# A selective-scan block on one Trainium2 core: TensorE's work for the next tile spread over its steps, and zero products added behind the scans

## Chip, cores, metric

The program runs on one core of a Trainium2 chip. The metric is the device time of one execution in microseconds (us), lower is better.

## What is computed

Eight images of 64x64 positions and 96 channels pass a Mamba-like layer and then a linear attention and a quantized feed-forward layer. Most of the time goes to the selective scan of the first layer, over K = 4 directions, D = 192 inner channels and 16 states, along 4096 positions:

```
def step(h, inp):
    ul, dl, Bl, Cl = inp
    dA = jnp.exp(dl[..., None] * A)
    h = dA * h + (dl * ul)[..., None] * Bl[:, :, None, :]
    y = jnp.einsum('bkdn,bkn->bkd', h, Cl)
    return (h, y)
...
x_dbl = jnp.einsum('bkdl,kcd->bkcl', xs, x_proj_w)      # delta's 6 rows, B's 16, C's 16
delta = jax.nn.softplus(dts + dt_proj_b[None, :, :, None])
return y + xs * Dk[None, :, :, None]
```

The four directions are: along rows, along columns, and both reversed. Their outputs are added up, normalized, gated and projected. The change touches the scan alone.

## The kernel before, in words

Every engine has its own hand-written program, and semaphores with counted values tie them together. For each image the scan stage goes through 16 **tiles** (4 directions of 4 tiles, 1024 positions each; `tiles`). A tile has U = 24 **units**: units 0 to 15 are the 16 states of the first 128 channels, units 16 to 23 hold the other 64 channels, two states to a unit in the two halves of the partitions. In directions 0 and 2 a tile is contiguous in the buffers `xa`, `xb`, `y0`, `y1`. In directions 1 and 3 `tile_of` (L344) reads them with a stride of 64 elements.

Work of one unit u in a tile:
- ScalarE computes the decay exp(delta*A) (`decay`, L849) into a ring of 3 buffers, or for every fourth unit (u % 4 == 2, `is_p`) into PSUM.
- TensorE spreads row u of B over the partitions into PSUM (`spread_b`, L560: two bf16 matmuls, L567), and VectorE multiplies it by delta*x (`mult`, L1139, L1145). For the `is_p` units GpSimd makes this product instead, from a row that a DMA spread (`new_state`, L1361, L1369).
- VectorE runs the scan (`scan`, L1147, L1163).
- GpSimd multiplies the state by C's row (`product`, L1353, L1359), which a DMA spread.
- TensorE adds the product to y in PSUM (`sum_y`, L580: float32, L592 for units 0 to 15, L594 with `fold` for 16 to 23), in the step 4 or 5 after the unit's own (`summed_at`, L98). A float32 matmul of 512 columns is two MATMUL instructions in the trace, so one unit's sum is four of them.

VectorE's order in a tile (L1167 to L1182) is, for a = 0, 4, ... 20: mult a, mult a+1, scan a, scan a+1, mult a+3, scan a+2, scan a+3. Between these stand `low` (L1112, L1115) behind scan 11, which completes the next tile's `stack`, and `finish_delta` (L1118, L1127) ahead of scan 18 and at the tile's end. `low` has both inputs in SBUF (`rest` and `stack`); the other instructions of VectorE in the tile have at most one there.

TensorE's order (L603 to L638): step v starts with the spread of unit v+3 (v % 4 == 0) or v+2 (v % 4 of 2 or 3), which waits for scan v because it reuses its PSUM banks; then come the sums that are due. Beside the steps, TensorE prepares the next tile: `project` behind step 4 (x_proj, four float32 matmuls, L532 and L534), `project_dt` for delta's first half behind step 12 and for its second half behind step 18 (L548, L549, bf16). `earlier_y` (L571, L577: two float32 matmuls a half) starts y's accumulation with what earlier directions left; it stands ahead of the first sum of units 0 and 16 (so in steps 5 and 21).

ScalarE's order (L893 to L914) has, beside the decays of unit v+2, `take_y` behind y's last sum, the copies of the last state to `carry` (`keep_states`, L864, L869), and for the next tile `take_projection` at v = 6, `middle` at v = 8 (L825: rounds `rest` for `stack`), `softplus` at v = 14 and v = 19. GpSimd's order (L1372 to L1385): product v, then at v = 7 `rests` (L1329, L1331: the remainder of the bf16 rounding, from which `middle` and `low` are made), at v = 18 and 23 `delta_x` (L1342); and `new_state` of unit v+3 where that is an `is_p` unit, so `new_state` 10 behind product 7 and `new_state` 14 behind product 11. SyncE's queue loads B's and C's rows in the order of the units; the load of C for unit u waits until unit u-8 has been summed (L443).

Between the scan stages of two images lie the norm, the gate, the attention and the feed-forward layer, which the change leaves alone.

## Time and profile before

| | us |
|---|---|
| median of 3 runs | 13555.56 |
| lowest and highest run | 13552.48, 13592.16 |
| the profiled execution: its time | 13562.66 |
| its span in the trace | 13560.5 |
| TensorE's mean granted clock in it | 0.869 |

"Busy" of an engine sums its instructions. In the timelines, neighbouring instructions of one line are merged: "x4" is four of them, and the second number is the time from the first's start to the last's end; in brackets stands the engine's idle time before them and what ended it.
### The profile page before, as it was taken

To read this page: it belongs to the slowest core of one execution; us is meant where nothing else is said; L and a number is where in the kernel's file an instruction comes from. 1 tells how busy PE (TensorE), PEld (TensorE's weight loads), DVE (VectorE), ACT (ScalarE), POOL (GpSimd) and SP (SyncE) were. 2 spreads that over 40 slices of the span, in tenths; PEclk is the share of its full clock that TensorE was granted. 3 is DMA by queue.
4 is the path that set the end of the run, shared out by engine and by line. 5 is a ranking of instruction groups with operands and counts; after the bars stand their busy time and mean duration, and the time that the engine had idled before them with its cause. 6 is when DMAs were issued, how large, how long until landed. Compare 5 with 4: busy or idle time off the path is not lost.

```text
span 13560.5 us, 105836 instructions
## 1 busy us (share of the span) xinstructions
PE 11123.4 (82%) x26416; PEld 4046.0 (30%) x26416; DVE 11462.3 (85%) x7614; ACT 5595.9 (41%) x6947; POOL 10054.9 (74%) x4420
## 2 busy tenths in 40 slices
PE   6888888888788887888878888788887888878887
PEld 2222332223322233222332223322232222422223
DVE  7898788987889878898788987889878898788986
ACT  3444344443444434444344443444434444344443
POOL 4888558885588855888558885688846888478884
PEclk8888888888888888898888888889888898888887
DMA  3555436554355543565436653456534565345652
GB/s 108 179 179 175 133 104 180 179 177 125 108 178 180 177 123 111 177 183 174 120 117 183 178 179 109 126 178 186 174 101 136 177 181 176 96 145 178 181 176 84
DMA packets 587163, 2078.44 MB, mean 153 GB/s; under 512 B 86860, under 2 KB 87404, under 8 KB 583334
## 3 DMA queue, kind: packets, MB, share of 16 engines
q1 hardware_dynamic: 586502, 2071.12, 50.5%
q8 instruction: 233, 3.82, 0.1%
q14 instruction: 428, 3.51, 0.1%
HBM read 2041.42 MB, written 29.36 MB: 153 GB/s over the span
## 4 chain that ended last, share of the span: by engine, by line
PE 38%; DVE 28%; issue 26%; ACT 6%; DVEq 1%; POOL 1%; DMA 0%; SPq 0%; ACTq 0%; POOLq 0%
DVE work L1163 17%; PE ps L592 10%; DVE ps L1145 5%; PE ps L577 4%; PE ps L567 4%; PE ps L594 4%; ACT ps L858 3%; PE ps L534 3%; PE ps L532 3%; DVE ps L1105 2%; PE ps L677 1%; PE ps L676 1%; PE ps L548 1%; ACT y L877 1%; PE ps L661 1%
## 5 line engine op out<-in xcount | busy, mean ns | idle before, releaser
L1359 POOL TENSOR_TENSOR work<-work 128x1024 f32<-128x1024 f32 x3072 | 7268.4, 2386 | 1349.2 <-DVE work L1163 1320.6
L592 PE MATMUL ps<-work,ident 128*128 128x512 f32 x8192 | 4287.4, 658 | 0.0
L1163 DVE TENSOR_TENSOR_SCAN work<-work,carry,ps 128x1024 f32<-128x1024 f32 x1728 | 3975.2, 2328 | 2.8
L1145 DVE TENSOR_TENSOR ps<-both,ps 128x1024 f32<-128x1024 f32 x2304 | 2765.5, 1216 | 843.8 <-PE ps L567 826.7
L567 PE MATMUL ps<-stack,sel_b 96*128 96x512 bf16 x4608 | 1548.2, 421 | 1956.3 <-DVE work L1163 1922.0
L862 ACT ACTIVATE work<-both,a_neg 128x1024 f32<-128x1024 f32 x2304 | 2604.9, 1144 | 504.1 <-DVE work L1163 478.4
L858 ACT ACTIVATE ps<-both,a_neg 128x1024 f32<-128x1024 f32 x768 | 857.9, 1117 | 3772.6 <-DVE work L1163 3772.3
L592 PEld LDWEIGHTS ps<-work,ident 128*128 128x128 f32 x8192 | 1737.9, 213 | 1797.8 <-issue 1550.1
L594 PE MATMUL ps<-work,fold 128*64 128x512 f32 x4096 | 2044.2, 636 | 0.0
L1369 POOL TENSOR_TENSOR work<-both,work 128x1024 f32<-128x1024 f32 x768 | 1803.5, 2348 | 6.1 <-POOL both L1342 3.3
L1163 DVE TENSOR_TENSOR_SCAN work<-ps,carry,work 128x1024 f32<-128x1024 f32 x576 | 1353.0, 2349 | 176.1 <-ACT carry L869 120.0
L567 PEld LDWEIGHTS ps<-stack,sel_b 96*128 96x128 bf16 x4608 | 314.1, 100 | 3846.1 <-DVE work L1163 3341.7
L1395 POOL CAST work<-work 128x512 fp8e5<-128x512 f16 x192 | 116.7, 645 | 1722.6 <-DVE work L1296 1718.5
L1163 DVE TENSOR_TENSOR_SCAN work<-work,ps 128x1024 f32<-128x1024 f32 x576 | 1289.7, 2266 | 1.0
L877 ACT COPY y<-ps 128x1024 f32<-128x1024 f32 (+1 forms) x256 | 375.4, 1466 | 1297.2 <-PE ps L594 866.7
L594 PEld LDWEIGHTS ps<-work,fold 128*64 128x64 f32 x4096 | 526.1, 143 | 1264.8 <-issue 1063.1
L577 PE MATMUL ps<-y,ident 128*128 128x512 f32 (+1 forms) x768 | 608.1, 923 | 129.6 <-ACT y L877 129.6
L835 ACT ACTIVATE dt<-ps 128x1024 f32<-128x1024 f32 x256 | 261.0, 1020 | 765.7 <-PE ps L549 765.7
L1105 DVE SCALAR_TENSOR_TENSOR ps<-work,taps,ps 128x504 f32<-128x504 f32 (+2 forms) x640 | 462.7, 725 | 116.0 <-PE ps L516 52.8
L1331 POOL TENSOR_TENSOR dt<-proj,stack 108x1024 f32<-108x1024 f32 x128 | 272.8, 2132 | 322.8 <-ACT stack L823 322.4
L1163 DVE TENSOR_TENSOR_SCAN work<-ps,work 128x1024 f32<-128x1024 f32 x192 | 439.4, 2289 | 76.2 <-ACT carry L869 42.6
L511 PE MATMUL ps<-padded,wconv 96*128 96x512 f32 x1024 | 491.4, 625 | 1.4 <-ACT xb L805 1.4
(155 smaller groups left out, 8378.3 us busy)
## 6 DMA issues: line engine op xcount, KB each, us to landing
work<-bc SPq DMA_DIRECT2D x2560, 512.0 KB, 4.2
work<-bc SPq DMA_DIRECT2D x2560, 256.0 KB, 5.7
bc<-proj SPq DMA_DIRECT2D x128, 128.0 KB, 4.6
both<-in_x SPq DMA_DIRECT2D x8, 1536.0 KB, 9.6
work<-in_x SPq DMA_DIRECT2D x8, 1536.0 KB, 6.4
out<-y SPq DMA_DIRECT2D x8, 1536.0 KB, 5.1
y<-in_conv_w SPq DMA_DIRECT2D x1, 864.0 KB
sel_b<-in_sel_b SPq DMA_DIRECT2D x1, 576.0 KB
```

What stands on the lines that cost most here:

```text
L567: m = pe.matmul(bank(2 * x_pair(u) + q), sel_b[:, u, :], stack[0:96, tile.s % 2, q * T:(q + 1) * T], start=True, stop=True)
L577: pe.matmul(ps[rows, YB + q, :], w_, tile_of(buf, rows, tile.k, tile.pos, q, 2), start=True, stop=False)
L592: m = pe.matmul(bank(YB + q), ident[:, :], p, start=False, stop=(u == U0 - 1))
L594: m = pe.matmul(ps[0:DH, YB + q, :], fold[:, :], p, start=False, stop=(u == U - 1))
L858: act.activation(pair(2 * x_pair(u)), src, ACT.Exp, scale=scale).then_inc(dp_ready, 1)
L862: act.activation(da[:, v_index(u) % DR, :], src, ACT.Exp, scale=scale).then_inc(da_ready, 1)
L877: act.copy(tile_of(y1 if half else y0, rows, tile.k, tile.pos), shaped(pair(YB, DH if half else P), tile.k)).then_inc(y_taken, 1)
L1105: dve.scalar_tensor_tensor(out=dst, in0=src, scalar=taps[:, t, tap:tap + 1], in1=dst, op0=ALU.mult, op1=ALU.add).then_inc(conv_tap, 1)
L1145: dve.tensor_tensor(x_, du[:, half_of(u), :], x_, ALU.mult).then_inc(mult_done, 1)
L1163: dve.tensor_tensor_scan(scan_order(h[:, u % HR, :], tile.k), scan_order(decay, tile.k), scan_order(new, tile.k), 0.0 if tile.first else c ...
L1359: pool.tensor_tensor(c_, h[:, u % HR, :], c_, ALU.mult).then_inc(p_done, 1)
L1369: pool.tensor_tensor(x_, du[:, half_of(u), :], x_, ALU.mult).then_inc(xp_ready, 1)
```

## The change

- `project` is cut in four pieces of one float32 matmul: piece 0 behind step 0, piece 1 behind step 2, pieces 2 and 3 behind step 4. `project_dt`'s first half is cut in two, behind steps 12 and 13; its second half moves from step 18 to step 20.
- `earlier_y` no longer starts the accumulation (the first sum does) but is added in between: for the first half behind steps 8 and 10, for the second behind step 22 and behind step 1 of the next tile.
- `add_zeros` puts, in front of those pieces, three matmuls behind steps v % 4 == 1 and four behind v % 4 == 3. They multiply a zero matrix `zerob` (bf16, 96 rows) by 512 columns of `sel_b` and add the result to y's bank. None stand where the step's sum is of unit 15 or 23 (steps 3 and 19). That is 34 a tile.
- ScalarE copies the carried states ahead of the decays and not behind them; `middle` moves from v = 8 to 9, the second `softplus` from 19 to 22. GpSimd's `rests` moves from behind product 7 to behind product 8.
- One more memset at the start clears `zerob`.

```diff
@@ -133,6 +133,7 @@
         ident = sb("ident", [P, P])
         identb = sb("identb", [P, P], BF16)
+        zerob = sb("zerob", [96, P], BF16)
         gavg = sb("gavg", [C, C])
         sel_b = sb("sel_b", [96, U, P], BF16)
         fold = sb("fold", [P, DH])
@@ -520,39 +521,48 @@
             group_stats(0)
             conv(0, range(16))
-            def project(m, tile):
-                if tile.s == 0:
+            def project(m, tile, pieces):
+                if 0 not in pieces:
+                    pass
+                elif tile.s == 0:
                     pe.wait_ge(conv_act, m * PER["conv_act"] + 16)
                     pe.wait_ge(in_copied, m * PER["in_copied"] + 16)
                 else:
                     pe.wait_ge(delta_ready, m * PER["delta_ready"] + tile.s * 2)
-                for q in range(2):
-                    pe.matmul(bank(MB + q), wx0[:, tile.k, :], tile_of(xa, slice(0, P), tile.k, tile.pos, q, 2),
-                              start=True, stop=False)
-                    mm = pe.matmul(bank(MB + q), wx1[:, tile.k, :],
-                                   tile_of(xb, slice(0, DH), tile.k, tile.pos, q, 2), start=False, stop=True)
-                mm.then_inc(proj_ready, 1)
-            def project_dt(m, tile, half):
-                if half == 0:
+                for piece in pieces:
+                    q = piece // 2
+                    if piece % 2 == 0:
+                        pe.matmul(bank(MB + q), wx0[:, tile.k, :],
+                                  tile_of(xa, slice(0, P), tile.k, tile.pos, q, 2), start=True, stop=False)
+                    else:
+                        mm = pe.matmul(bank(MB + q), wx1[:, tile.k, :],
+                                       tile_of(xb, slice(0, DH), tile.k, tile.pos, q, 2), start=False, stop=True)
+                if 3 in pieces:
+                    mm.then_inc(proj_ready, 1)
+            def project_dt(m, tile, half, parts):
+                if 0 not in parts:
+                    pass
+                elif half == 0:
                     pe.wait_ge(stack_ready, m * PER["stack_ready"] + tile.s + 1)
                 else:
                     pe.wait_ge(delta_ready, m * PER["delta_ready"] + tile.s * 2 + 1)
                 rows, cols = slice(96, 96 + NDT), slice(half * P, (half + 1) * P)
-                for q in range(2):
+                for q in parts:
                     src = stack[rows, tile.s % 2, q * T:(q + 1) * T]
                     pe.matmul(bank(MB + q), wdt1[rows, tile.k, cols], src, start=True, stop=False)
                     mm = pe.matmul(bank(MB + q), wdt2[rows, tile.k, cols], src, start=False, stop=True)
-                mm.then_inc(dt_ready, 1)
-            project(0, start)
-            project_dt(0, start, 0)
-            project_dt(0, start, 1)
+                if 1 in parts:
+                    mm.then_inc(dt_ready, 1)
+            project(0, start, range(4))
+            project_dt(0, start, 0, range(2))
+            project_dt(0, start, 1, range(2))
             def image(b, more):
@@ -568,14 +578,13 @@
                                       stack[0:96, tile.s % 2, q * T:(q + 1) * T], start=True, stop=True)
                     m.then_inc(b_ready, 1)
-                def earlier_y(tile, half):
+                def earlier_y(tile, half, q):
                     rows = slice(0, DH) if half else slice(0, P)
                     buf, w_ = ((xb if half else xa, dskip[rows, half, rows]) if tile.k == 0
                                else (y1 if half else y0, ident[rows, rows]))
-                    for q in range(2):
-                        pe.matmul(ps[rows, YB + q, :], w_, tile_of(buf, rows, tile.k, tile.pos, q, 2),
-                                  start=True, stop=False)
+                    pe.matmul(ps[rows, YB + q, :], w_, tile_of(buf, rows, tile.k, tile.pos, q, 2),
+                              start=False, stop=False)
                 def sum_y(tile, u, parts):
@@ -583,15 +592,13 @@
                     if u in (0, U0) and 0 in parts:
                         if tile.s * 2 + half > 0:
                             pe.wait_ge(y_taken, b * PER["y_taken"] + tile.s * 2 + half)
-                        pe.sem_inc(passed, 1)
-                        earlier_y(tile, half)
                     pe.wait_ge(p_done, b * PER["p_done"] + tile.s * U + u + 1)
                     for q in parts:
                         p = cp[:, u % CR, q * T:(q + 1) * T]
                         if half == 0:
-                            m = pe.matmul(bank(YB + q), ident[:, :], p, start=False, stop=(u == U0 - 1))
+                            m = pe.matmul(bank(YB + q), ident[:, :], p, start=(u == 0), stop=(u == U0 - 1))
                         else:
-                            m = pe.matmul(ps[0:DH, YB + q, :], fold[:, :], p, start=False, stop=(u == U - 1))
+                            m = pe.matmul(ps[0:DH, YB + q, :], fold[:, :], p, start=(u == U0), stop=(u == U - 1))
                     if 1 in parts:
                         m.then_inc(y_summed, 1)
@@ -599,6 +606,17 @@
                     due = [unit(v - lag) for lag in (5, 4)]
                     return [(t, u) for t, u in due if t is not None and summed_at(u) - u == v - t.s * U - u]
+                def add_zeros(v):
+                    for lag in (5, 4):
+                        _, un = unit(v - lag)
+                        if un is not None and summed_at(un) == un + lag and un not in (U0 - 1, U - 1):
+                            n = DH if half_of(un) else P
+                            for _ in range((0, 3, 0, 4)[v % 4]):
+                                pe.matmul(ps[0:n, YB, :], zerob[:, 0:n],
+                                          sel_b[:, 0:4, :].rearrange("p u n -> p (u n)"), start=False, stop=False)
+                            return
                 def step(v):
@@ -625,17 +643,29 @@
                 spread_b(start, 1, None)
                 for tile in tiles:
                     nxt = tiles[tile.s + 1] if tile.s + 1 < TILES else None
+                    prv = tiles[tile.s - 1] if tile.s else None
                     for v in range(U):
                         step(tile.s * U + v)
+                        add_zeros(tile.s * U + v)
+                        if prv is not None and v == 1:
+                            earlier_y(prv, 1, 1)
                         if nxt is not None:
+                            if v in (0, 2):
+                                project(b, nxt, (v // 2,))
                             if v == 4:
-                                project(b, nxt)
-                            if v == 12:
-                                project_dt(b, nxt, 0)
-                            if v == 18:
-                                project_dt(b, nxt, 1)
+                                project(b, nxt, (2, 3))
+                            if v in (12, 13):
+                                project_dt(b, nxt, 0, (v - 12,))
+                            if v == 20:
+                                project_dt(b, nxt, 1, range(2))
+                        if v in (8, 10):
+                            earlier_y(tile, 0, (v - 8) // 2)
+                        if v == 22:
+                            earlier_y(tile, 1, 0)
                 for v in range(UNITS, UNITS + 4):
                     step(v)
+                    if v == UNITS + 1:
+                        earlier_y(tiles[-1], 1, 1)
                 pe.wait_ge(y_taken, b * PER["y_taken"] + 2 * TILES)
@@ -757,9 +787,9 @@
                                           start=(m_ == 0), stop=(m_ == HM - 1))
                     m.then_inc(f2_ready, 1)
                 if more:
-                    project(b + 1, start)
-                    project_dt(b + 1, start, 0)
-                    project_dt(b + 1, start, 1)
+                    project(b + 1, start, range(4))
+                    project_dt(b + 1, start, 0, range(2))
+                    project_dt(b + 1, start, 1, range(2))
                     pe.wait_ge(f_rounded, b * PER["f_rounded"] + 8)
@@ -898,19 +928,19 @@
                             take_y(prv, 1)
                         if v == 20:
                             take_y(tile, 0)
-                        decays(tile.s * U + v + 2)
                         if v % 2 == 0:
                             t, u = unit(tile.s * U + v - 2)
                             if t is not None:
                                 keep_states(t, u)
+                        decays(tile.s * U + v + 2)
                         if nxt is not None:
                             if v == 6:
                                 take_projection(b, nxt)
-                            if v == 8:
+                            if v == 9:
                                 middle(b, nxt)
                             if v == 14:
                                 softplus(b, nxt, 0)
-                            if v == 19:
+                            if v == 22:
                                 softplus(b, nxt, 1)
                 take_y(tiles[-1], 1)
@@ -1048,6 +1078,7 @@
             step(dve.tensor_scalar(wdt_b[96:96 + NDT, :], mid, wdt_mask[:, 1:2], None, ALU.mult))
             step(dve.memset(xn[:, :, :], 0.0))
             step(dve.memset(ones_d[:, :], 1.0 / D))
+            step(dve.memset(zerob[:, :], 0.0))
             step(dve.memset(eps[:, :], 1e-5))
             step(dve.memset(proj[96:P, :], 1.0))
             step(dve.tensor_reduce(dsum[:, :], ds[:, :, :], AX_X, ALU.add))
@@ -1374,7 +1405,7 @@
                     for v in range(U):
                         product(tile, v)
                         if nxt is not None:
-                            if v == 7:
+                            if v == 8:
                                 rests(b, nxt)
                             if v == 18:
                                 delta_x(b, nxt, 0)
@@ -1405,7 +1436,7 @@
 N_LOADS = 29
-N_SETUP = 7 + 7 + 8 + 8
+N_SETUP = 7 + 7 + 8 + 8 + 1
 def kernel(**a):
```

## Rows read from the trace of the kernel before

**Rows 1.** The page, part 1: busy time, share of the span, instructions.
```profile
PE 11123.4 (82%) x26416; PEld 4046.0 (30%) x26416; DVE 11462.3 (85%) x7614; ACT 5595.9 (41%) x6947; POOL 10054.9 (74%) x4420
```
**Rows 2.** Stretch: length, busy us (x) by engine, PEclk, DMA, GB/s; 15 tiles of image 2.
```profile
1861.70:3188.30 1326.60, 1086.52 (x2317) 355.24 (x2318) 1191.02 (x676) 565.70 (x653) 1162.77 (x495) 0.88 0.59 177
```
**Rows 3.** The same view of three single tiles, from first scan to first scan.
```profile
1950.02:2032.94 82.92, 70.14 (x157) 23.40 (x156) 78.89 (x47) 37.29 (x46) 77.36 (x34) 0.90 0.64 192
2650.96:2739.90 88.94, 69.17 (x157) 23.45 (x156) 83.54 (x46) 37.28 (x46) 76.48 (x34) 0.90 0.60 179
2386.07:2475.00 88.93, 75.65 (x157) 23.77 (x156) 78.80 (x47) 38.79 (x46) 78.34 (x34) 0.88 0.61 179
```
**Rows 4.** Waits, whole span: who for whom, us in total, times, longest.
```profile
DVE ps L1145 <- PE ps L567: 826.7, 394, 6.8
...
DVE work L1163 <- ACT carry L869: 162.6, 467, 2.4
```
**Rows 5.** Timeline of VectorE in the contiguous tile that starts at 2650.96.
```profile
2661.39 2.33 DVE L1145 TENSOR_TENSOR ps<-both,ps 128x1024 f32<-128x1024 f32 x2
...
2674.76 2.52 DVE L1145 TENSOR_TENSOR ps<-both,ps 128x1024 f32<-128x1024 f32 x2 [0.60 <-PE ps L567]
...
2687.76 5.96 DVE L1115 TENSOR_TENSOR stack<-dt,stack 38x1024 bf16<-38x1024 f32 x1
...
2708.30 2.52 DVE L1145 TENSOR_TENSOR ps<-both,ps 128x1024 f32<-128x1024 f32 x2 [1.62 <-PE ps L567]
...
2724.94 1.23 DVE L1145 TENSOR_TENSOR ps<-both,ps 128x1024 f32<-128x1024 f32 x1 [1.77 <-PE ps L567]
```
**Rows 6.** Timeline of VectorE in the strided tile that starts at 2386.07.
```profile
2415.34 2.52 DVE L1145 TENSOR_TENSOR ps<-both,ps 128x1024 f32<-128x1024 f32 x2 [6.06 <-PE ps L567]
```
**Rows 7.** VectorE's waits in direction 1 (4 tiles, 2211.5 to 2564.6).
```profile
DVE ps L1145 <- PE ps L567: 32.5, 17, 6.4
```
**Rows 8.** Timeline of GpSimd in the tile of rows 5.
```profile
2676.64 2.15 POOL L1331 TENSOR_TENSOR dt<-proj,stack 108x1024 f32<-108x1024 f32 x1
2678.73 2.37 POOL L1369 TENSOR_TENSOR work<-both,work 128x1024 f32<-128x1024 f32 x1
2681.04 9.30 POOL L1359 TENSOR_TENSOR work<-work 128x1024 f32<-128x1024 f32 x4
2690.29 2.35 POOL L1369 TENSOR_TENSOR work<-both,work 128x1024 f32<-128x1024 f32 x1
```
**Rows 9.** VectorE in the tile that starts at 1950.02.
```profile
1987.31 1.34 DVE L1115 TENSOR_TENSOR stack<-dt,stack 38x1024 bf16<-38x1024 f32 x1
```
**Rows 10.** GpSimd in the tile of rows 9.
```profile
1980.61 10.26 POOL L1359 TENSOR_TENSOR work<-work 128x1024 f32<-128x1024 f32 x4
```
**Rows 11.** Groups by line: count, busy us, mean ns.
```profile
L1115 DVE TENSOR_TENSOR stack<-dt,stack 38x1024 bf16<-38x1024 f32 x128 | 291.8, 2279 | 110.7 <-ACT stack L828 107.0
```
**Rows 12.** Timeline of TensorE in the tile of rows 5.
```profile
2653.89 5.36 PE L594 MATMUL ps<-work,fold 128*64 128x512 f32 x12
2659.30 0.60 PE L567 MATMUL ps<-stack,sel_b 96*128 96x512 bf16 x2
...
2698.55 1.03 PE L567 MATMUL ps<-stack,sel_b 96*128 96x512 bf16 x2 [6.66 <-DVE work L1163]
...
2704.03 0.38 PE L548 MATMUL ps<-stack,padded 26*128 26x512 bf16 x1
2704.25 0.37 PE L549 MATMUL ps<-stack,padded 26*128 26x512 bf16 x1
...
2719.87 0.60 PE L567 MATMUL ps<-stack,sel_b 96*128 96x512 bf16 x2 [2.70 <-DVE work L1163]
```
**Rows 13.** Timeline of TensorE in the tile of rows 6.
```profile
2401.60 1.88 PE L532 MATMUL ps<-xa,wx 128*128 128x512 f32 x2
...
2409.19 3.79 PE L577 MATMUL ps<-y,ident 128*128 128x512 f32 x4
```
**Rows 14.** Granted clock in two stretches (columns as in rows 2).
```profile
2401.60:2406.30 4.70, 4.70 (x7) 0.78 (x5) 4.46 (x3) 3.66 (x6) 4.64 (x2) 1.00 0.55 188
2698.60:2703.40 4.80, 4.80 (x7) 2.10 (x8) 4.56 (x3) 2.37 (x4) 4.64 (x2) 0.51 0.00 0
```

## The prediction

> **What bounds the kernel now.** I read the page first, then the stretch of the scans, single tiles, the waits, and last the engines' timelines side by side. VectorE is busy 85% of the span, TensorE 82%, GpSimd 74% [rows 1]. Inside the scans VectorE and GpSimd are close together: 1191 and 1163 us of 1326.6 for 15 tiles, so a tile takes 88.4 us and both have some 78 to 79 us of work in it [rows 2]. No engine is the bound alone; the tile is a ring in which each waits for the others. VectorE waits most for the spread of B on TensorE, 826.7 us in all [rows 4]. A tile can do with 82.9 us; others take 88.9 [rows 3].
>
> The timelines tell why, and there are two different causes. **In a strided tile** one wait of 6.06 us ahead of mult 8 [rows 6]: the spread stands in TensorE's order behind `project` and `earlier_y`. Four of their instructions take 3.79 us, 0.95 each [rows 13], against 5.36 / 12 = 0.45 of a contiguous one [rows 12], and they do so at a granted clock of 1.00 [rows 14]: there it is the strided reading that costs, not the clock. **In the contiguous tile** the same wait is 0.60 us, and another thing costs more: `low` takes 5.96 us [rows 5] where it takes 1.34 in the tile of 82.9 us [rows 9]. GpSimd's rows explain both. In the slow case `rests`, `new_state` 10, products 8 to 11 and `new_state` 14 run without a gap from 2676.64 to 2692.6 [rows 8], and `low`, started at 2687.76, ends at 2693.72, one bare `low` behind them. In the quick case GpSimd's four products take 10.26 us and not 9.30 [rows 10]: there `low` went first and product 11 stood for 1 us. Product 10 ended 0.2 us behind `low`'s start in both tiles; it is a race for something that both need, decided by whether product 11 is ready when product 10 ends. `low`'s mean of 2.28 us [rows 11] says that some 128 x (2.28 - 1.31) / 4.65 = 27 of 128 lose it now.
>
> **The change, part by part**, against the profiled execution's 13562.66 us, which is 7 above the median of the runs. I number stretches of four units, a = 0 to a = 20; a stretch without a wait is about 12.5 us.
>
> *Stretch a = 4.* `project` loses two pieces and `earlier_y` leaves altogether. In a strided tile what stays ahead of the spread of unit 8 is 4 x 0.95 + a sum of 1.8 + zeros, some 6.5 us within the 5.8 us between scans 4 and 6, and the spread has 1.5 us of slack. The 6.06 us wait goes, and with its refill (mult pairs of 2.52 and not 2.33 [rows 5]) that is -6.3. In a contiguous tile the 0.60 goes, -0.8.
>
> *Stretch a = 0.* It takes up what was moved, and it has the least room: with units 19 to 23 of the previous tile to be summed, the 12 matmuls of steps 0 and 1 run from 2653.89 right up to the spread at 2659.30 [rows 12]. Now stand ahead of that spread a piece of `project` (0.86), three zero products and a piece of `earlier_y` (0.86). A bf16 matmul comes every 0.22 us (2704.03 to 2704.25 [rows 12]), so the zeros are 0.65; together 2.4 us, of which 1.5 is cover (the mult started at 2661.39 [rows 5]): +0.9. Behind the spread follow a sum's half and the second piece, so the next spread is late by 0.9 again: **+1.8 contiguous**. Strided, each of the three pieces costs 1.0 more: two of them ahead of the first spread, one ahead of the second: **+4.6**, nearly all that was won at a = 4.
>
> *ScalarE.* The carried copy no longer stands behind the decay, so the 0.24 us in front of the `is_p` scans (162.6 us in 467 waits [rows 4]) falls to about 0.14, since the decay in front ends at about the same time. Six a tile: -0.6. `middle` and the second `softplus` are later but in time: `middle` ends some 1.3 us ahead of `low`, `softplus` 1 us ahead of `finish_delta`; if that cover goes, each microsecond of it lands on VectorE.
>
> *Stretches a = 16 and 20.* `project_dt` is taken out from between the spreads of unit 20 and 21. The contiguous tile waits 1.77 us there [rows 5]. TensorE had idled 2.70 us before [rows 12], after which matmuls ran at half clock. Three zeros leave 2.0 us of it, so the clock will still fall at times. I take -1.2 contiguous, and -1.6 strided, where direction 1 has 32.5 / 4 = 8.1 us of such waits a tile [rows 7], 2.0 beside the big one.
>
> *GpSimd, and what is late next.* `rests` moved behind product 8 changes the order of GpSimd's instructions between product 7 and 11, not their sum: 11.3 us from the start of product 7 to that of product 10, in a row. VectorE, without its waits at mult 8 and at scan 10, now needs 0.9 us less from scan 7 to `low`. So at `low`'s start product 10 has 0.22 + 0.9 = 1.1 us to go, product 11 is ready behind it and `new_state` 14 behind that. **`low` then loses the race in every tile**, in the strided ones too, where the 6 us wait had given GpSimd time to catch up. It takes 1.1 + 2.32 + 2.32 + 1.12 = 6.9 us: +0.9 on the contiguous tile of rows 5, +5.6 on a strided one. The bounds of this term are 0 (it gets in at once) and 5.6; the rows with product 10 still at work are nearest, and they say 5.96.
>
> *Stretch a = 12.* A stalled VectorE starves TensorE: 6.66 us idle, then half clock, 0.51, for the next 4.8 us [rows 12, 14], and the spread of unit 16 comes 1.62 us late [rows 5]. With zeros in the way that is 2.1: +0.5 contiguous, +2.1 strided.
>
> *The zeros themselves.* 34 x 0.22 = 7.4 us a tile at full clock, twice that at half. Most lies in TensorE's waits for scans (it has 13 to 20 us idle in a tile [rows 3]); what lies on the path is counted above. A zero memset at the start is nothing beside 13.5 ms. SyncE's load of C for unit 11 waits for the sum of unit 3, which stands behind a piece of `earlier_y` now, 0.9 to 1.9 us later; GpSimd's lateness hides that.
>
> *Sum.* Contiguous: 88.9 - 0.8 - 0.6 - 1.2 + 1.8 + 0.9 + 0.5 = **89.5**. Strided: 88.9 - 6.3 - 0.6 - 1.6 + 4.6 + 5.6 + 2.1 = **92.7**. Eight and seven of these make 1365 us an image where rows 2 has 1326.6: +38, times 8 images = +306 on 13562.66, less 7: **13860 us**. The terms of a = 0, `low` and a = 12 are worth 1.5 us a tile either way together: 13580 to 14060.
>
> **A rule against this reading.** `low` stands through two whole GpSimd instructions that started after it had [rows 5, 8]. The Trainium skill (SBUF — State Buffer, "Who interferes with whom") says that a VectorE instruction with two SBUF inputs contends with a GpSimd instruction that reads SBUF, and that whoever issues first holds the shared ports for the whole instruction. By that rule `low` should wait for product 10 alone, and the time would be that of rival 2.
>
> **Rivals.**
> 1. *`low` gets in (chance 0.23, faster).* If VectorE is held up by 0.9 us anywhere between scans 7 and 11, or if C's load for unit 11 is so late that GpSimd pauses, product 10 ends in time. For it: at present 101 of 128 get in. Against it: the stall that made room is what the change removes. Each tile loses the 5.6 and the 2.1 of above, and pays up to 0.3: 82.1 and 85.3. Per image 1254 us, -72.7, times 8 = -582: **12975 us**.
> 2. *The ports change hands at the end of product 10 (0.09, faster).* `low` takes 1.1 + 1.2 = 2.3, and a = 12 waits 0.3: 83.1 and 86.3, 1269 us an image, -462: **13095 us**.
> 3. *TensorE becomes the bound (0.08, slower still).* If after `low`'s stall the half clock outlasts a = 12, zeros and spread pieces cost double through a = 16 and 20: 3 us a tile more, 15 x 3 x 8 = 360: **14220 us**.
>
> That the zeros don't hold the clock at all is within the first case: they lie then where they cost least, and the half clock stays where rows 14 has it.
>
> **Numbers.** The forecast has 0.60, of which 0.06 lies within 0.3% of before (13515 to 13596), about what a measurement of this kernel can tell from no change. Faster: 0.23 + 0.09 = 0.32. Slower: 0.54 + 0.08 = 0.62. Signs are mixed, so the range must reach to rival 1: 12900 to 14060; the likeliest case's own is 13580 to 14060.
>
> **What would show it.** Right: L1115's mean near 6.8 us; no wait of 6 us ahead of mult 8; waits ahead of mults 4 and 5 of 1.8 us together, 4.6 in strided tiles; GpSimd without a gap from product 7 to `new_state` 14, then idle for over 6 us; PEclk 0.5 behind it. Wrong: L1115's mean at 1.3 (rival 1) or 2.3 (rival 2); mults 4 and 5 without a wait, which would mean that steps 0 to 2 have more room than I counted; a PEclk of 1.00 through whole tiles.

## The result and the profile after

The changed kernel takes 14340.15 us (median of 4 runs, 14333.25 to 14374.43) where the kernel before takes 13565.38 (4 runs): the ratio is 1.0573, 95% interval 1.0549 to 1.0598. It is slower by 5.7%. The forecast was 13860 with a range of 12900 to 14060: the direction was right, the size was not.

Where the time went, from starts of scans in the two traces (spans 14337.3 and 13560.5, so 776.8 us to explain): the first 15 tiles of an image take 1413.6 us on the mean of eight images, before 1327.0, which makes 8 x 86.6 = 693; the last tile 4.6 us more, 37; what lies behind the last image's scans 46 us more; the other stretches between the scans of two images take 283.5 us in both. Those 46 us are no work of the scan: they come from a state of TensorE's clock that other kernels here show too (last section).

The stretch view of the same places as [rows 2, 3]: 15 tiles of image 2, the contiguous tile that was [rows 5]'s, and the strided one of [rows 6].
```profile
1948.76:3363.45 1414.69, 1187.05 (x2817) 391.55 (x2818) 1262.26 (x676) 563.69 (x654) 1150.36 (x495) 0.90 0.55 166
2793.05:2885.75 92.70, 75.62 (x191) 25.54 (x190) 84.41 (x46) 37.16 (x46) 76.87 (x34) 0.92 0.57 172
2513.29:2609.11 95.82, 82.79 (x191) 26.54 (x190) 84.53 (x47) 38.77 (x46) 77.81 (x34) 0.91 0.58 166
```
The granted clock rose by 0.02, TensorE's busy time too, and every one of the 120 tiles got longer, by 0.7 us or more. The groups by line, against [rows 11]:
```profile
L1146 DVE TENSOR_TENSOR stack<-dt,stack 38x1024 bf16<-38x1024 f32 x128 | 834.5, 6520 | 110.7 <-ACT stack L858 106.9
L617 PE MATMUL ps<-sel_b,zerob 96*128 96x512 bf16 x4328 | 1156.3, 382 | 0.0
```
VectorE's waits in the changed kernel, against [rows 4] (us in total, times, longest):
```profile
DVE ps L1176 <- PE ps L577: 1119.2, 618, 4.5
...
DVE work L1194 <- ACT carry L899: 71.8, 300, 0.4
```
`low` (L1146 now) takes 6.5 us and not 2.3 on the mean: the 120 inside scan stages are all long, the eight ahead of them take 1.2. The longest wait for a spread fell from 6.8 to 4.5 us, but there are 618 waits in place of 394, and their sum rose from 826.7 to 1119.2 us. VectorE's timeline in the contiguous tile:
```profile
2805.89 1.23 DVE L1176 TENSOR_TENSOR ps<-both,ps 128x1024 f32<-128x1024 f32 x1 [2.30 <-PE ps L577]
2808.48 1.23 DVE L1176 TENSOR_TENSOR ps<-both,ps 128x1024 f32<-128x1024 f32 x1 [1.36 <-PE ps L577]
...
2820.06 2.34 DVE L1176 TENSOR_TENSOR ps<-both,ps 128x1024 f32<-128x1024 f32 x2
...
2828.24 2.35 DVE L1194 TENSOR_TENSOR_SCAN work<-ps,carry,work 128x1024 f32<-128x1024 f32 x1 [0.24 <-ACT ps L888]
...
2832.86 6.83 DVE L1146 TENSOR_TENSOR stack<-dt,stack 38x1024 bf16<-38x1024 f32 x1
```
Mult 8 (2820.06) waits for nothing now, mults 4 and 5 (2805.89, 2808.48) wait 3.7 us together, and `low` takes 6.83. GpSimd beside it:
```profile
2822.63 2.34 POOL L1400 TENSOR_TENSOR work<-both,work 128x1024 f32<-128x1024 f32 x1
2824.95 2.34 POOL L1390 TENSOR_TENSOR work<-work 128x1024 f32<-128x1024 f32 x1
2827.25 2.12 POOL L1362 TENSOR_TENSOR dt<-proj,stack 108x1024 f32<-108x1024 f32 x1
2829.34 6.97 POOL L1390 TENSOR_TENSOR work<-work 128x1024 f32<-128x1024 f32 x3
2836.27 2.34 POOL L1400 TENSOR_TENSOR work<-both,work 128x1024 f32<-128x1024 f32 x1
2844.54 4.66 POOL L1390 TENSOR_TENSOR work<-work 128x1024 f32<-128x1024 f32 x2 [5.93 <-DVE work L1194]
```
Products 9 to 11 start at 2829.34 and then 2.3 apart, so product 11 starts 1.1 us behind `low`'s start; `low` ends 1.1 us after `new_state` 14 (2836.27 + 2.3). TensorE around the tile's start, which is where the forecast fell short:
```profile
2787.19 1.83 PE L601 MATMUL ps<-work,fold 128*64 128x512 f32 x2
2788.95 1.97 PE L586 MATMUL ps<-y,ident 64*64 64x512 f32 x2
2790.84 1.03 PE L577 MATMUL ps<-stack,sel_b 96*128 96x512 bf16 x2
2791.81 3.96 PE L601 MATMUL ps<-work,fold 128*64 128x512 f32 x6
2795.60 1.03 PE L617 MATMUL ps<-sel_b,zerob 96*64 96x512 bf16 x4
2796.56 0.61 PE L577 MATMUL ps<-stack,sel_b 96*128 96x512 bf16 x2
```
And the stretch view of the time just ahead (its columns are those of [rows 2], the granted clock the third from the end):
```profile
2786.80:2793.50 6.70, 6.70 (x10) 1.12 (x9) 5.81 (x5) 2.74 (x4) 6.70 (x4) 0.54 0.04 15
```
Scan 0 is done at 2795.3 (the tile starts at 2793.05), but the spread that waits for it comes at 2796.56: steps 22 and 23 ran at half clock, 0.54 in this stretch (one float32 matmul, two instructions, in 1.83 us and not 1.07), behind them stand four zero products, and the backlog goes into stretch a = 0, which has the least room.

### The profile page after: what moved, and what is told of

Same layout as the page of the kernel before. It is cut to its first block, busy times and chain, and to the rows that moved or that the text cites. A ratio compares the mean times of both kernels' runs of the same rounds, so it can differ in the third digit from the quotient of the medians.

```text
span 14337.3 us, 114485 instructions
## 1 busy us (share of the span) xinstructions
PE 12082.0 (84%) x30744; PEld 4380.4 (31%) x30744; DVE 12028.1 (84%) x7615; ACT 5585.3 (39%) x6947; POOL 9965.3 (70%) x4420
## 4 chain that ended last, share of the span: by engine, by line
PE 45%; DVE 25%; issue 23%; ACT 4%; DVEq 1%; POOL 1%; SPq 0%; DMA 0%; ACTq 0%; POOLq 0%
DVE work L1194 17%; PE ps L601 11%; PE ps L599 10%; PE ps L577 6%; DVE ps L1176 4%; PE ps L586 3%; ACT ps L888 3%; PE ps L617 2%; PE ps L540 2%; PE ps L537 2%; DVE ps L1136 2%; PE ps L512 1%; PE ps L707 1%; PE ps L706 1%; DVE stack L1146 1%
## 5 line engine op out<-in xcount | busy, mean ns | idle before, releaser
L1390 POOL TENSOR_TENSOR work<-work 128x1024 f32<-128x1024 f32 x3072 | 7172.9, 2355 | 2172.9 <-DVE work L1194 2079.4
L599 PE MATMUL ps<-work,ident 128*128 128x512 f32 x8192 | 4214.5, 645 | 4.3 <-ACT y L907 4.3
L1176 DVE TENSOR_TENSOR ps<-both,ps 128x1024 f32<-128x1024 f32 x2304 | 2779.5, 1218 | 1137.0 <-PE ps L577 1119.2
L599 PEld LDWEIGHTS ps<-work,ident 128*128 128x128 f32 x8192 | 1688.3, 209 | 1848.5 <-issue 1621.4
L601 PE MATMUL ps<-work,fold 128*64 128x512 f32 x4096 | 2187.1, 667 | 5.3 <-ACT y L907 4.5
L617 PE MATMUL ps<-sel_b,zerob 96*128 96x512 bf16 x4328 | 1156.3, 382 | 0.0
L1146 DVE TENSOR_TENSOR stack<-dt,stack 38x1024 bf16<-38x1024 f32 x128 | 834.5, 6520 | 110.7 <-ACT stack L858 106.9
L617 PEld LDWEIGHTS ps<-sel_b,zerob 96*128 96x128 bf16 x4328 | 443.5, 102 | 996.5 <-issue 790.9
L586 PE MATMUL ps<-y,ident 128*128 128x512 f32 (+1 forms) x768 | 649.1, 933 | 0.0
```

The lines of the kernel that those rows point to most:

```text
L586: pe.matmul(ps[rows, YB + q, :], w_, tile_of(buf, rows, tile.k, tile.pos, q, 2), start=False, stop=False)
L599: m = pe.matmul(bank(YB + q), ident[:, :], p, start=(u == 0), stop=(u == U0 - 1))
L601: m = pe.matmul(ps[0:DH, YB + q, :], fold[:, :], p, start=(u == U0), stop=(u == U - 1))
L617: pe.matmul(ps[0:n, YB, :], zerob[:, 0:n], sel_b[:, 0:4, :].rearrange("p u n -> p (u n)"), start=False, stop=False)
L1146: dve.tensor_tensor(stack[rows, tile.s % 2, :], rest[rows, :], stack[rows, tile.s % 2, :], ALU.subtract).then_inc(stack_ready, 1)
L1176: dve.tensor_tensor(x_, du[:, half_of(u), :], x_, ALU.mult).then_inc(mult_done, 1)
```

## Experiments

All gaps below are means over the 120 tiles that have a next one, from the start of scan u to that of scan u+1. A gap without a wait is 4.46 us behind scans 3, 7, 15 and 19. "Lost" counts the tiles in which `low` takes over 4 us. Ratios are to the kernel before measured beside each run (13533 to 13546 us). The expectations name their theories by letters, and a letter can mean another thing in another run. In e1 and e3, A is that the loss is `low`, held off by GpSimd; B is that GpSimd has no time to spare, so that a pause for `low` only comes back later.

**e1 and e3: let `low` go first.** Both take the kernel (changed, before) and add:
```diff
                     for v in range(U):
+                        if v == 11 and nxt is not None:
+                            pool.wait_ge(stack_ready, b * PER["stack_ready"] + nxt.s + 1)
+                            pool.sem_inc(passed, 1)
                         product(tile, v)
```

> The changed kernel, but GpSimd waits for the next tile's stack (low's result) ahead of product 11. Theory A (low loses the race for the SBUF ports in every tile, and half clock behind it makes the spread of unit 16 late): low's mean falls from 6.5 to about 2.3 us, the gap from scan 15 to scan 16 from 7.3 to 4.6, together 7 us a tile, 14340 - 7 x 120 = 13500. Theory B (GpSimd is itself at its limit, so a pause for low only comes back later): low's mean falls too, but the tile gets 3 us shorter at most, 13980.

> The kernel before with the same wait of GpSimd ahead of product 11. Theory A: the 27 calls of low that lose the race cost 4.65 us each and up to 2 us behind them, so 13565 - 180 = 13385, and L1115's mean is 1.3 to 1.4 us. Theory B: every tile pays for the pause, +1 us x 93 - 125 = same or 0.3% slower.

e1: 13513.18 us, ratio to before 0.9994 (0.9980 to 1.0007). e3: 13387.21, 0.9892 (0.9875 to 0.9908). Both times lie within 15 us of theory A. In e1 a part of that is luck: the gap behind scan 15 was to fall to 4.6 and fell to 6.12, and 45 us come from the clock's state behind the last image (209.6 us there in e1, 254.8 in the changed kernel). VectorE's timeline in e1, at the same tile:
```profile
2684.85 2.22 DVE L1146 TENSOR_TENSOR stack<-dt,stack 38x1024 bf16<-38x1024 f32 x1
2687.10 2.36 DVE L1176 TENSOR_TENSOR ps<-both,ps 128x1024 f32<-128x1024 f32 x2
```
And GpSimd's in e1:
```profile
2681.31 4.67 POOL L1390 TENSOR_TENSOR work<-work 128x1024 f32<-128x1024 f32 x2
2687.32 2.35 POOL L1390 TENSOR_TENSOR work<-work 128x1024 f32<-128x1024 f32 x1 [1.34 <-DVE stack L1146]
```
`low` waits for product 10 alone (1.1 us) and runs. The gap behind scan 11 falls from 11.63 to 7.07, that behind scan 15 from 7.25 to 6.12. One wait on GpSimd takes 6.5 us off a tile (94.24 to 87.75), 779 us in 120 tiles, and gives back the whole loss: without the race, the rest of the change is worth nothing, neither way. In e3 the mean of `low` is 1310 ns and none is lost.

The traces show what decides the race: how much of product 10 is left when `low` starts. In the kernel before, the 27 lost have 0.26 to 0.46 us left, the others at most 0.32; in the changed kernel it is 0.94 to 1.68 in every tile. Without the wait that e1 and e3 add, no `low` in any trace got in where more than 0.32 us was left. Product 11 needs the state of scan 11, which ends where `low` starts; why some 0.3 us is the border was not tested, and neither was which resource the two engines share: the runs show that `low` stands while GpSimd goes from one instruction straight to the next.

**e2 and e4: the zero products.** e2 is the changed kernel with `range((0, 0, 0, 0)[v % 4])`; e4 is the kernel before with `zerob` and `add_zeros` alone.

> The changed kernel without its zero products. Theory A (zeros cost only where they stand in a stretch that TensorE already fills: a = 0, where the four of step 23 and the three of step 1 stand in front of spreads, and a = 12): 2.5 us a tile back, about 1 us lost to more half clock, so 14160. Theory C (the zeros' 7.4 us of TensorE a tile are the loss): 13500. Theory D (they hold the clock as meant): slower, 14600.

> The kernel before with nothing but the zero products added, behind the same steps. Theory A: they cost where TensorE is full (a = 0 and a = 4), 1 to 2 us a tile, and give part back by less half clock: 13565 to 13700. Theory C: 7.4 us x 128 = 14500. Theory D: faster than before, below 13500.

e2: 14035.07, 1.0393 (1.0333 to 1.0454). In the changed kernel the zeros cost 2.4 us a tile: the gap behind scan 3 falls from 9.51 to 8.35, behind scan 15 from 7.25 to 6.47, the rest in small parts. Theory A's 14160 had 1 us a tile lost again to half clock; the gaps behind scans 19 and 21 lengthen by 0.26 together.

e4: 13463.96, 0.9927 (0.9893 to 0.9960). Its tiles take 86.59 us, those of e3, where no `low` is lost either, 86.99: the zeros by themselves bring the gap behind scan 19 from 6.47 to 5.42 and that behind scan 21 from 4.55 to 4.06 (the share of full clock behind scan 19 rises from between 0.05 and 0.11 to between 0.42 and 0.65, by direction), and lose 0.65 behind scan 7 and 0.3 each behind scans 15 and 23. No `low` loses in e4; at its start product 10 has at most 0.30 us left. That the longer wait ahead of mult 8 lets GpSimd catch up fits, and was not tested. The time is on theory D's side (below 13500) and not in A's 13565 to 13700, though A named one stretch rightly that pays (a = 4). So the zeros do what they are for, 0.4 us a tile in all against e3, where TensorE has room, and cost in a full stretch.

**e5, e8, e9, e11: what makes `low` lose.** The edits: e5 is the changed kernel with
```diff
-                            if v == 9:
+                            if v == 8:
                                 middle(b, nxt)
...
-                            if v == 8:
+                            if v == 7:
                                 rests(b, nxt)
```
e9 is the same edit backwards on the kernel before (7 to 8, 8 to 9) and nothing else; e8 has in addition the copies ahead of the decays and the second `softplus` at 22; e11 is e5 without zero products.

> The changed kernel with rests back behind product 7 and middle at v = 8. Theory A (GpSimd's instructions between product 7 and product 10 have the same sum in either order, and VectorE's lost wait ahead of mult 8 decides the race): L1146 keeps its mean of 6.5 us, low loses in all 120 tiles, 14340 within 0.5%. Theory E (the new place of rests is what makes product 10 late): low wins in most tiles, 13600.

> The kernel before with only the changed orders on ScalarE and GpSimd: carried copies ahead of the decays, middle at 9, second softplus at 22, rests behind product 8; TensorE as before. Theory A: nothing there is on the path, 27 of 128 calls of low lose as before, 13535 within 0.4%. Theory E: rests later makes low lose in more tiles, 13700 or more. A third reading, that the copies' order is worth the 0.1 us per is_p scan that the prediction gave it: 13480.

> The kernel before with rests behind product 8 and middle at v = 9, and nothing else (ScalarE's copies and second softplus as before). Theory G (rests behind product 8 cannot use the time in which GpSimd waits for scan 8, so product 10 ends 0.9 to 1.1 us behind low's start with or without the wait ahead of mult 8): low loses in all 120 tiles, L1115's mean 6.4 us, 14240 within 0.5%. Theory H (the copies or the second softplus made e8 slow): 13535 within 0.5% and e8's time stays to be explained.

> The kernel before with TensorE's pieces dealt out (and second softplus and the copies as in the change), without zero products and with rests behind product 7. Theory A (the wait ahead of mult 8 is gone, so product 10 is late by itself): low loses in 60 to 120 tiles, 13900 within 1.5%. Theory G alone (the place of rests is the whole of it): low loses in 30 or fewer tiles, about 13400.

| | us | ratio (95%) | lost | gap behind scan 11 | tile |
|---|---|---|---|---|---|
| before | 13565.38 | | 27 | 7.11 | 88.5 |
| changed | 14340.15 | 1.0573 (1.0549 to 1.0598) | 120 | 11.63 | 94.2 |
| e9: rests at 8 alone | 14234.15 | 1.0506 (1.0489 to 1.0524) | 120 | 11.45 | 94.2 |
| e8: all order changes | 14238.97 | 1.0523 (1.0506 to 1.0541) | 120 | 11.47 | 94.2 |
| e11: TensorE's pieces, rests at 7 | 14225.50 | 1.0501 (1.0484 to 1.0519) | 102 | 10.83 | 90.9 |
| e5: changed, rests at 7 | 14294.04 | 1.0553 (1.0522 to 1.0583) | 67 | 9.21 | 91.8 |

e8 went against my theory A, and e9 as theory G had it: moving one GpSimd instruction behind another makes the kernel before 5% slower, with TensorE's order untouched. The other orders of e8 are worth nothing beside it (94.19 us a tile, 94.20 in e9). GpSimd in e9:
```profile
2811.22 2.34 POOL L1369 TENSOR_TENSOR work<-both,work 128x1024 f32<-128x1024 f32 x1
2814.18 2.35 POOL L1359 TENSOR_TENSOR work<-work 128x1024 f32<-128x1024 f32 x1 [0.61 <-DVE work L1163]
2816.49 2.13 POOL L1331 TENSOR_TENSOR dt<-proj,stack 108x1024 f32<-108x1024 f32 x1
2818.58 6.97 POOL L1359 TENSOR_TENSOR work<-work 128x1024 f32<-128x1024 f32 x3
```
In the kernel before, `rests` filled the time until scan 8 was done [rows 8]; behind product 8 it leaves 0.61 us idle ahead of it and stands in the way after. Product 11 starts at 2823.2, and `low` had started at 2822.32. e5 and e11 show the other half: with `rests` in its old place, TensorE's new order makes 67 of 120 lose with the zeros and 102 without them; the gap behind scan 7 is 5.08 us in e5, 4.72 in e11 and 8.82 before. (Both also have the new orders on ScalarE, which e8 shows to be worth nothing.) So `rests` alone costs every tile, and TensorE's pieces alone cost most. Two times of the table need a caution: in e5 and e11 all stretches behind an image's scans were some 45 us longer than in the kernel before, 360 us that have nothing to do with tiles (see the last section). By the tiles alone e11 would stand at 1.024, near the 13900 that theory A gave it, where the measured 14225 lies outside. e5's time is within the 0.5% that its theory A asked, but by luck: its tiles are 2.4 us shorter than the changed kernel's and 53 of 120 get in, where A had none and E had most.

**e6, e7, e10, e12: relieve the tile's start.** e6 is e1 with `earlier_y`'s second half out of it:
```diff
-                        if prv is not None and v == 1:
-                            earlier_y(prv, 1, 1)
...
-                        if v == 22:
-                            earlier_y(tile, 1, 0)
+                        if v in (21, 22):
+                            earlier_y(tile, 1, v - 21)
```
e7 is e6 without the zeros of steps 23 and 1; e10 is e6 with `rests` at 7 and `middle` at 8; e12 is e10 with
```diff
+                for _ in range(8):
+                    pe.matmul(bank(MB), zerob[:, :], sel_b[:, 0:4, :].rearrange("p u n -> p (u n)"),
+                              start=True, stop=True)
                 pe.wait_ge(y_taken, b * PER["y_taken"] + 2 * TILES)
```

> e1 (the changed kernel with GpSimd's wait for the stack), and earlier_y's second half behind steps 21 and 22 in place of 22 and the next tile's 1. Theory A (stretch a = 0 is full on TensorE, each piece in it delays the spreads of units 4 and 5 by its length): the gap from scan 3 to 4 falls by 0.9 us in contiguous tiles and 1.9 in strided ones, 13513 - 165 = 13350. Theory F (the half clock at the tile's end sets that gap, whatever stands there): 13513 within 0.3%.

> e6 without the four zero products behind step 23 and the three behind step 1 (27 a tile are left). Theory A: those seven are 1.5 us at full clock and up to 2.4 at half, in front of the spreads of units 4 and 5: the gap from scan 3 to 4 falls by 1.5 us or more, e6 - 180 = 13170. Theory D (they hold the clock over the tile's border): slower than e6, and more half clock at units 0 to 4.

> e6 with rests behind product 7 and middle at 8. Theory G: GpSimd gets to product 10 up to 1 us earlier, so low waits less for its end: its mean falls from 2.2 to 1.5 us, 0.7 us a tile, 13184 - 85 = 13100. Rival (GpSimd is full in either order, as e5's tiles with 67 losses suggest): within 0.2% of 13184.

> e10 with eight zero products more an image, into a free bank, where TensorE waits for y's last copy ahead of the norm. In e10's trace three of seven stretches between two images' scans took 327 us and four 284, and the trace shows the clock falling to half 16 to 18 us behind the last scan, in that wait, and staying there for 96 us. Theory K (that wait decides which of the two it is): all stretches take 284 us and the runs lie within 0.3% of each other near 13100. Rival (the clock's state at that point comes from the scans before it): the spread of e10 (13099 to 13240) stays.

e6: 13183.76, 0.9743 (0.9726 to 0.9759), twice the gain that A gave it, where F had none: the gap behind scan 3 falls from 9.33 to 6.96, that behind scan 23 from 6.16 to 5.60 and that behind scan 7 stays (4.87 after 4.73); the share of full clock behind scans 23 and 0, by direction, rises from between 0.15 and 0.58 to between 0.75 and 1.00. TensorE in the changed kernel ahead of step 22, and in e6 at the same place of the same tile:
```profile
2879.13 0.69 PE L577 MATMUL ps<-stack,sel_b 96*128 96x512 bf16 x2 [1.87 <-DVE work L1194]
...
2566.21 1.07 PE L586 MATMUL ps<-y,ident 64*64 64x512 f32 x2
2568.03 0.61 PE L577 MATMUL ps<-stack,sel_b 96*128 96x512 bf16 x2 [0.75 <-DVE work L1189]
```
The stretch view of the tile's border in e1 and in e6:
```profile
2637.14:2644.17 7.03, 7.03 (x10) 1.22 (x9) 5.81 (x5) 2.74 (x4) 7.03 (x4) 0.51 0.02 8
2568.18:2573.89 5.71, 5.71 (x15) 1.45 (x14) 5.71 (x5) 2.74 (x4) 5.71 (x3) 1.00 0.13 45
```
The changed kernel and e1 have a wait of 1.7 to 1.9 us there in every tile, behind which the clock falls. The kernel before has 0.7 us or none, because `earlier_y` stood in step 21: by moving it behind step 22 the change opened the wait. The piece behind step 21 leaves 0.8 us of it or none. Its length and the half clock both leave the tile's start; no run takes them apart.

e7: 13247.44, 0.9787 (0.9756 to 0.9818). The tile is 0.1 us shorter (84.68), not 1.5: the gap behind scan 3 falls by 0.39 and that behind scan 15 grows by 0.40. With the start relieved, those seven zeros cost next to nothing, theory A was wrong in that, and the time is higher because two of its stretches between scans took 328 us.

e10: 13169.27 (13099.41 to 13239.83), 0.9704 (0.9649 to 0.9758): the tile gains 0.2 us, and `low`'s mean falls from 2.21 to 2.05 us, not to the 1.5 of theory G; the rival, no gain, was nearer.

e12: 13102.77 (13098.04 to 13106.97), **0.9672** (0.9659 to 0.9685), 3.3% faster than the kernel before and the best median of all. Its five runs differ by 9 us where e10's four differ by 140, two of them at e12's level.

## Why the prediction was right and wrong

Forecast and measured change, in us, of the gaps of the two tiles that the forecast was made from:

| stretch (gap behind scan) | tile of [rows 5]: forecast, measured | tile of [rows 6]: forecast, measured |
|---|---|---|
| a = 0 (3) | +1.8, +3.9 | +4.6, +6.3 |
| a = 4 (7) | -0.8, -0.9 | -6.3, -6.3 |
| `low` (11) | +0.9, +0.9 | +5.6, +5.6 |
| a = 12 (15) | +0.5, +0.6 | +2.1, +2.9 |
| a = 16 and 20 (19, 21) | -1.2, -1.9 | -1.6, -2.3 |
| ScalarE's copies | -0.6, 0.0 | -0.6, 0.0 |
| border to the next tile (23) | no term, +1.2 | no term, +0.8 |
| whole tile | +0.6, +3.8 | +3.8, +7.0 |

- **Stretch a = 0: the step that failed.** Forecast +1.8 and +4.6 us; on the mean the gap behind scan 3 is 8.52 contiguous and 10.63 strided, where 4.46 is free of waits: 4.1 and 6.2, some 1.9 us a tile or 220 us more than forecast. I counted what stands behind steps 0 to 2 and left out what comes from before: four zeros behind step 23, a piece of `earlier_y` behind 22, both at half clock, 0.54. The same backlog delays the next tile's first spreads: waits behind scan 23 are 0.9 us where they were 0.3, which had no term. e6 took out the half clock and the piece behind step 1, and 2.4 of the 4.9 us behind scan 3 went.
- **The race: right, mechanism and size.** Forecast 6.9 us for `low` in every tile, measured 6.83 in the tile of [rows 5] and 6.87 on the mean of 120; GpSimd without a gap until `new_state` 14, then 5.93 us idle (forecast: over 6); product 11 1.1 us behind `low`'s start, as forecast. e1 gives it its price, 6.5 us a tile. The chance of 0.32 for faster was on this not happening. (The tile of [rows 5] had lost the race already. The contiguous tiles start from 87.7 us on the mean, and the gap that holds `low` grows by 3.6 in them.)
- **The order of GpSimd's instructions changes, not their sum: true, but wrong as a reason.** I gave the loss to the lost wait ahead of mult 8 alone. e9 shows that the place of `rests` is enough alone.
- **Stretch a = 12**: forecast 2.1 of wait, measured 7.25 - 4.46 = 2.8. The zeros' part is 0.8 of it (e2), where I gave them 0.5.
- **ScalarE's copies: forecast -0.6, measured -0.1 at most.** Most of these scans wait 0.24 us for `carry` as before, scan 10 waits 0.24 us for the decay instead; the gap behind scan 5 went from 3.65 to 3.63. The fall of the waits for `carry` from 162.6 to 71.8 us is not theirs: e8, with the copies moved, still has 146.7.
- **Stretch a = 4 right, a = 16 and 20 in the right direction.** The 6.06 us wait is gone (gap behind scan 7 from 10.40 to 5.19 strided); the gaps behind scans 19 and 21 fell from 6.52 and 4.52 to 4.58 and 3.69, 2.8 us together, twice the forecast.
- **The last tile's 37 us and the 46 us behind the last image** were in no term. The second is the clock's state of the last section, which no stretch of the kernel before shows.
- **The range.** 1.5 us a tile either way is 180 us, which makes 13680 to 14040 and not 13580 to 14060; both end below 14340.
- Of the rivals, 3 came near in time, 14220, but not in its mechanism: a = 16 and 20 became quicker. Rival 2, the rule of whole instructions, did not happen: `low` stood through two GpSimd instructions that started after it. By the Trainium skill (SBUF — State Buffer, "Who interferes with whom") the port pair is an exclusive lock; what e1 adds is that `low` goes as soon as GpSimd pauses once; at the ends of products 10 and 11, with GpSimd's next instruction ready, it did not.

The costs that I put too low have one thing in common: each took the pieces as they stand, at full clock, with nothing carried over from the stretch before.

## What to carry to other kernels

Where two engines with equal load share a resource, look at who arrives first, not at how long each works: product 10 had mostly 0.2 us left at `low`'s start in the kernel before and 0.9 to 1.5 in e9, and that was worth 5%. One explicit wait that lets the short instruction pass (e3, three lines) was the cheapest gain found here, 1.1%. Removing a stall can take away the time in which another engine caught up, so ask of each stall who lives on it. When work is dealt out over steps, add up each stretch with what reaches it from the one before, at the clock that it has there; fill waits, not full stretches.

## What the hardware showed that I had not expected

The stretch between two images' scans, whose code none of the experiments but e12 touches, takes one of two times. From e10, the stretch view of two such stretches, and of the norm's part in each:
```profile
3185.81:3469.54 283.73, 248.96 (x859) 130.85 (x858) 167.14 (x236) 107.56 (x192) 27.73 (x30) 0.81 0.09 36
8061.49:8388.63 327.14, 293.59 (x859) 140.68 (x858) 167.59 (x236) 107.09 (x192) 27.42 (x30) 0.68 0.09 32
3201.00:3281.00 80.00, 76.17 (x194) 33.29 (x194) 41.05 (x65) 39.47 (x83) 0.00 (x0) 0.89 0.10 40
8080.00:8175.00 95.00, 94.23 (x106) 23.83 (x106) 34.77 (x51) 30.71 (x53) 0.00 (x0) 0.50 0.06 24
```
TensorE's timeline in e10 at the start of the quicker one, then of the slower one:
```profile
3202.16 1.13 PE L669 MATMUL ps<-y,ones_d 128*128 128x512 f32 x2 [1.95 <-ACT y L902]
...
8077.83 1.13 PE L669 MATMUL ps<-y,ones_d 128*128 128x512 f32 x2 [1.95 <-ACT y L902]
8078.89 1.36 PE L670 MATMUL ps<-y,ones_d 64*128 64x512 f32 x2
8080.17 2.07 PE L669 MATMUL ps<-y,ones_d 128*128 128x512 f32 x2
```
TensorE's timeline in e12 at the same place:
```profile
8032.94 1.90 PE L667 MATMUL ps<-sel_b,zerob 96*128 96x512 bf16 x8
8034.99 1.12 PE L672 MATMUL ps<-y,ones_d 128*128 128x512 f32 x2
```
Before the norm's matmuls TensorE waits 1.95 us for ScalarE, in both. In some passes the clock goes to its lower level (1.2 GHz) right after, and then it stays there for 95 us although TensorE is busy 94.23 of 95. The Trainium skill (TensorE: Matmul & The Clock Gate, Part 1, "What's actually happening") has it that activity releases the throttle; in this stretch activity alone did not. Eight zero products in the wait kept all seven stretches of e12 at 281 to 284 us. That one state is worth some 45 us an image, up to 2.6% of the kernel, and it fits the spread of e7 and e10 and most of e4's.

It also explains the last image. The stretch view behind its scans, in the kernel before and in the changed one:
```profile
13371.50:13411.50 40.00, 40.00 (x78) 10.78 (x77) 26.01 (x39) 24.83 (x42) 0.00 (x0) 1.00 0.00 0
14102.50:14142.50 40.00, 40.00 (x41) 9.98 (x40) 13.01 (x20) 11.68 (x20) 0.00 (x0) 0.50 0.00 0
```
What decides the state is not shown in full. The traces of the kernel before, e1, e3, e8 and e9 have no slow stretch at all, and those of e5 and e11 nothing but slow ones, with the same wait: so what runs ahead of it has a part, and e12 shows in five runs that filling the wait is enough for the kernel of e10. Why the state lasts is open too: the same matmuls run at either level, and no run here varied them.
